# Router by VectorE's top-eight operations, token weights spread in two transfers, and a new order of steps

**Profile.** The page is one execution under the profiler, slowest core; times in us unless marked ns, Lnnn a source line. Parts: engine busy times, 40 slices in busy tenths (PEclk is TensorE's granted clock), DMA queues, the critical chain, the costliest instruction groups (busy, mean ns, idle before and its releaser), DMA issues.

```text
span 300.7 us, 4959 instructions; the slowest of 8 cores (298.1 to 300.7 us)
## 1 busy us (share of the span) xinstructions
PE 272.0 (90%) x1653; PEld 160.0 (53%) x1653; DVE 241.8 (80%) x573; ACT 202.0 (67%) x371; POOL 53.4 (18%) x70
## 2 busy tenths in 40 slices
PE   5499999998999999879666976999999999999995
PEld 2255555564555555446411545366666766665553
DVE  1469999998899999679998988579997777878652
ACT  1158999890689999996885386687856454745441
POOL 8200000005000000015653542401131032010000
PEclk9599999999999999999895796699999999999999
DMA  6999998000000000000000000064133606075530
GB/s 153 315 322 324 324 323 254 4 2 0 0 2 2 0 2 0 0 2 2 3 0 0 2 0 0 4 215 140 77 103 142 229 15 240 4 243 228 150 135 27
DMA packets 10633, 30.00 MB, mean 100 GB/s; under 512 B 2056, under 2 KB 5232, under 8 KB 9584
## 3 DMA queue, kind: packets, MB, share of 16 engines
q1 hardware_dynamic: 10608, 29.68, 30.0%
HBM read 27.98 MB, written 1.71 MB: 99 GB/s over the span
## 4 chain that ended last, share of the span: by engine, by line
PE 70%; DVE 14%; ACT 5%; issue 5%; DMA 3%; POOL 1%; SPq 0%; DVEq 0%; ACTq 0%; POOLq 0%
PE psX L1482 15%; PE psA L1292 9%; PE psF L1292 6%; PE psW L1292 6%; PE psX L1292 6%; DVE arena L499 4%; DMA arena<-in_x_dram 3%; PE psA L1426 3%; PE psW L1433 3%; PE psF L1391 2%; ACT arena L710 2%; PE psA L1265 2%; PE psW L1444 2%; PE psA L1467 2%; PE psX L1467 2%
## 5 line engine op out<-in xcount | busy, mean ns | idle before, releaser
L1482 PE MATMUL psX<-arena,w2f 128*128 128x392 f32 x128 | 48.8, 501 | 0.0
L710 ACT ACTIVATE arena<-arena 128x784 bf16<-128x784 f32 (+1 forms) x52 | 44.1, 848 | 0.4
L1246 DVE TENSOR_TENSOR arena<-arena 128x392 f32<-128x392 f32 x64 | 34.0, 567 | 6.3 <-DMA arena<-token_weights 2.7
L1292 PE MATMUL psA<-arena 128*128 128x392 f16 x144 | 27.2, 345 | 5.7 <-DVE arena L911 5.7
L869 ACT ACTIVATE arena<-psA,rwT 128x392 f32<-128x392 f32 x32 | 18.6, 583 | 15.9 <-PE psA L1469 15.9
L1482 PEld LDWEIGHTS psX<-arena,w2f 128*128 128x128 f32 x128 | 22.4, 190 | 11.0 <-issue 0.9
L706 ACT ACTIVATE arena<-arena 128x784 f16<-128x784 f32 (+1 forms) x34 | 27.5, 810 | 0.4
L813 ACT ACTIVATE arena<-arena,bh 128x1568 f32<-128x1568 f32 x16 | 24.9, 1596 | 2.7 <-DVE arena L499 1.7
L1292 PE MATMUL psX<-arena 128*128 128x392 f16 x144 | 25.8, 332 | 0.1
L1292 PE MATMUL psW<-arena 128*128 128x392 f16 x144 | 25.8, 332 | 0.0
L1292 PE MATMUL psF<-arena 128*128 128x392 f16 x144 | 25.8, 332 | 0.0
(11 more groups left out here) (212 smaller groups left out, 568.6 us busy)
## 6 DMA issues: line engine op xcount, KB each, us to landing
arena<-in_x_dram SPq DMA_DIRECT2D x16, 784.0 KB, 18.8
arena<-token_weights SPq DMA_DIRECT2D x8, 1568.0 KB, 7.9
out_dram<-arena SPq DMA_DIRECT2D x8, 196.0 KB, 7.7
arena<-in_L_conv_w_dram SPq DMA_DIRECT2D x2, 576.0 KB, 13.5
w1f<-in_L_ffn_w_dram SPq DMA_DIRECT2D x1, 512.0 KB, 17.1
w2f<-in_L_ffn_w_dram SPq DMA_DIRECT2D x1, 512.0 KB, 16.1
token_weights<-arena SPq DMA_DIRECT2D x8, 12.2 KB
bh<-in_L_attn_bh_dram SPq DMA_DIRECT2D x4, 0.1 KB
```

Source lines behind the costliest of these rows:

```text
L710: return a_.activation(squares, v, ACT.Square, accum_out=sums[:, 1, n:n + 1])
L1246: v_.tensor_tensor(weighed[:, v % WEIGHED_RING, :], hidden[:, v % HIDDEN_RING, :], spread[:, b % SPREAD_RING, j * HALF:(j + 1) * HALF], AL ...
L1292: ins = mm(dst[:, b, 0:HALF], cw[:, c, k * P:(k + 1) * P], pad[:, b * ROWS + k // 3:b * ROWS + k // 3 + ROWS, k % 3:k % 3 + SIDE], start=( ...
L1482: mm(acc[:, 0:HALF], w2f[:, j, :], weighed[:, v % WEIGHED_RING, :], start=False, stop=(j == EXPERTS - 1)).then_inc(s_down, 1)
```

**Starting point.**

| | before |
|---|---|
| median of the timed runs | 302.08 us (301.79 to 302.69) |
| profiled execution | 302.53 us, span of its slowest core 300.7 us |
| TensorE busy | 272.0 us (90%) |
| VectorE busy | 241.8 us (80%), 573 instructions |
| ScalarE busy | 202.0 us (67%) |
| GpSimd busy | 53.4 us (18%) |
| chain that ended last | TensorE 70%, VectorE 14%, ScalarE 5%, issue 5%, DMA 3% |
| spreading the token weights | 8 transfers, 1568.0 KB each, median 7.9 us from issue to landing |

**Task.**

```python
x = clip(batchnorm(conv3x3(sign(clip(batchnorm(conv3x3(sign(x), sign(w1))))), sign(w2)) + x))
t = tokens(x)                                  # (32, 784, 128)
n = layer_norm(t)
h = tanh(n @ Wt [:, :, None] + n @ Wx [:, None] + bh)
t = t + softmax(h @ Wa + ba, in a band of 32) @ n
n = layer_norm(t)
logits = n @ router_w.T                        # 8 experts
rw, re = top_k(softmax(logits), 2); rw = rw / rw.sum(-1)
moe = n
for e in range(8):
    y = gelu(n @ w1[e] + b1[e]) @ w2[e] + b2[e]
    moe = moe + combine[:, e:e+1] * y          # combine holds rw at re, else 0
out = t + moe
```

**Change tried.** Three things. The router: sixteen VectorE steps (maximum, first place of the maximum, mask, and again for the second) become top-eight maxima (`max`, one instruction for each of four token columns), the places of these (`max_index`, also four), a comparison of two places with the expert numbers, one product with 1 + tanh, and one sum; the factor 0.5 moves into `finish`. The spread of a group's weights is two transfers of four experts each, with a semaphore each, and `weigh` waits for the second one at its fifth expert. And ORDER is new from its first step on (the steps are the same, apart from the router's).

```diff
-ORDER, in part:
...
-    keep_rstd 1 0, put_queries 1 0, normalise 1 3, keep_probs 0 0, tanh 1 0, tanh 1 1, band 0 0, band 0 1, band
-    0 2, band 0 3, square_t1 0 0, tanh 1 2, tanh 1 3, band_max 0 0, band_max 0 1, band_max 0 2, exp 0 3,
-    band_max 0 3, subtract_max 0 0, subtract_max 0 1, subtract_max 0 2, score 1 1, score 1 2, keep_probs 0 1,
-    sum 0 0, sum 0 1, turn_probs 0 1, inverse 0 0, subtract_max 0 3, divide 0 0, scale_queries 1 0, turn_x2 0 0,
-    inverse 0 1, scale_keys 1 0, widen 0 0, add 1 0, add 1 1, add 1 2, add_values 0 0, keep_x2 0 0, high_x2 0 0,
-    divide 0 1, logits 0 0, weigh_values 0 1, tanh 1 4, tanh 1 5, gate 0 0, square_t1 0 1, turn_t1 0 1, score 1
-    3, score 1 4, turn_weights 0 0, copy_weights 0 0, score 1 5, add 1 3, widen 0 1, t1_sum 0 0, up 0 0, t1_rstd
-    0 0, t1_var 0 0, tanh 1 6, add 1 4, add 1 5, t1_normalise 0 0, add 1 6, keep_weights 0 0, residual 0 0, best
-    0 0, low_x2 0 0, up 0 1, best_hits 0 0, score 1 6, turn_x2 0 1, tanh 1 7, best_order 0 0, first_best 0 0,
-    best_one 0 0, keep_x2 0 1, mask_best 0 0, second 0 0, high_x2 0 1, score 1 7, turn_probs 0 2, add_values 0
-    1, second_hits 0 0, sum 0 2, logits 0 1, second_order 0 0, weigh_values 0 2, gap 0 0, first_second 0 0,
-    turn_scores 1 0, inverse 0 2, second_one 0 0, both 0 0, difference 0 0, keep_probs 0 2, keep_scores 1 0,
-    gelu 0 0, gelu 0 1, turn_t1 0 2, up 0 2, tilt 0 0, up 0 3, up 0 4, up 0 5, gate 0 1, sum 0 3, turn_weights 0
...
+ORDER, in part:
...
+    window_rstd 1 3, keys 1 0, tanh 1 2, spread_rstd 1 0, sum 0 0, sum 0 1, tanh 1 3, keep_probs 0 1, widen 0 0,
+    keep_warm 0 0, widen 0 1, subtract_max 0 2, inverse 0 0, band 0 3, inverse 0 1, divide 0 0, divide 0 1,
+    keep_x2 0 0, high_x2 0 0, scale_queries 1 0, scale_keys 1 0, turn_probs 0 0, band_max 0 3, tanh 1 4, gate 0
+    0, add 1 0, add 1 1, add_values 0 0, subtract_max 0 3, keep_warm 0 1, weigh_values 0 0, turn_probs 0 1, tanh
+    1 5, gelu 0 0, add 1 2, add 1 3, t1_rstd 0 0, t1_sum 0 0, t1_var 0 0, turn_t1 0 0, sum 0 2, score 1 0, score
+    1 1, score 1 2, t1_normalise 0 0, copy_weights 0 0, square_t1 0 1, turn_x2 0 0, add 1 4, score 1 3, inverse
+    0 2, logits 0 0, low_x2 0 0, up 0 0, up 0 1, top 0 0, gelu 0 1, weigh_values 0 1, turn_t1 0 1, keep_weights
+    0 0, gap 0 0, turn_weights 0 0, residual 0 0, top_index 0 0, sum 0 3, gelu 0 2, chosen 0 0, tilt 0 0, divide
+    0 2, add_values 0 1, tanh 1 6, tanh 1 7, keep_x2 0 1, weights 0 0, high_x2 0 1, score 1 4, add 1 5, up 0 2,
+    up 0 3, up 0 4, round_weights 0 0, score 1 5, score 1 6, turn_x2 0 1, inverse 0 3, rest_weights 0 0,
+    turn_probs 0 2, score 1 7, add 1 6, logits 0 1, t1_sum 0 1, up 0 5, t1_var 0 1, add 1 7, weigh_values 0 2,
+    gelu 0 3, keep_probs 0 2, t1_normalise 0 1, up 0 6, divide 0 3, gelu 0 4, residual 0 1, turn_scores 1 0,
+    low_x2 0 1, turn_t1 0 2, top 0 1, top_index 0 1, chosen 0 1, keep_scores 1 0, gate 0 1, square_t1 0 2, down
...
+PIECES = 2
...
@@ -248,7 +239,7 @@
         ones = sb("ones", [P, WIN])
         band01 = sb("band01", [TILE, WIN])
         edges = sb("edges", [TILE, NT, BAND])
-        rev = sb("rev", [TOK, LT, EXPERTS])
+        expert_no = sb("expert_no", [TOK, 2, EXPERTS])
         neg_half = sb("neg_half", [P, NT])
         wqk = sb("wqk", [P, 2, UNITS])
         wqkc = sb("wqkc", [P, 2, UNITS])
@@ -332,8 +323,13 @@
         cTh, at = shared(arena, at, [STACK, 2, HALF], F16)
         tw, at = shared(arena, at, [TOK, LT, STACK])
         tw_high, at = shared(arena, at, [TOK, LT * EXPERTS], F16)
-        rt, at = shared(arena, at, [TOK, 7, LT * EXPERTS])
-        rs, at = shared(arena, at, [TOK, 8, LT])
+        top, at = shared(arena, at, [TOK, LT, EXPERTS])
+        place, at = shared(arena, at, [TOK, LT, EXPERTS])
+        place = place.bitcast(U32)
+        chosen, at = shared(arena, at, [TOK, LT, 2, EXPERTS])
+        tilt, at = shared(arena, at, [TOK, LT, 2, EXPERTS])
+        gap, at = shared(arena, at, [TOK, LT, 2])
+        gate, at = shared(arena, at, [TOK, LT, 2])
         spread, at = shared(arena, at, [P, SPREAD_RING, HALF * EXPERTS])
         hidden, at = shared(arena, at, [P, HIDDEN_RING, HALF])
         weighed, at = shared(arena, at, [P, WEIGHED_RING, HALF])
@@ -429,7 +425,7 @@
         s_mm1 = sem("up_done")
         s_gelu = sem("gelu_done")
         s_put = sem("token_weights_stored")
-        s_spread = [sem(f"token_weights_spread_{k}") for k in range(SPREAD_RING)]
+        s_spread = [[sem(f"token_weights_{i}_spread_{k}") for k in range(SPREAD_RING)] for i in range(PIECES)]
         s_weighed = sem("hidden_weighed")
         s_down = sem("down_done")
         s_fin = sem("half_finished")
@@ -560,8 +556,10 @@
                 sp.wait_ge(s_put, 16 * (n + 1))
                 if n >= SPREAD_RING:
                     sp.wait_ge(s_weighed, EXPERTS * (n - SPREAD_RING + 1))
-                sp.dma_start(spread[:, n % SPREAD_RING, :], weights_d[n].rearrange("e t -> (e t)").unsqueeze(0)
-                             .to_broadcast([P, HALF * EXPERTS])).then_inc(s_spread[n % SPREAD_RING], 16)
+                for k in range(PIECES):
+                    e0, e1 = EXPERTS // PIECES * k, EXPERTS // PIECES * (k + 1)
+                    sp.dma_start(spread[:, n % SPREAD_RING, HALF * e0:HALF * e1], weights_d[n, e0:e1].rearrange("e t -> (e t)")
+                                 .unsqueeze(0).to_broadcast([P, HALF * (e1 - e0)])).then_inc(s_spread[k][n % SPREAD_RING], 16)
 
             def store(n):
                 b, j = n // QUAD, n % QUAD
@@ -606,7 +604,7 @@
             link(g_.affine_select(out=band01[:, :], in_=band01[:, :], compare_op=ALU.is_ge, fill=0.0,
                                   base=BACK - 1 + EDGE, pattern=[[-1, WIN]], channel_multiplier=1))
 
-            link(g_.iota(rev[:, :, :], pattern=[[0, LT], [-1, EXPERTS]], base=EXPERTS, channel_multiplier=0,
+            link(g_.iota(expert_no[:, :, :], pattern=[[0, 2], [1, EXPERTS]], base=0, channel_multiplier=0,
                          allow_small_or_imprecise_dtypes=True))
 
 
@@ -846,7 +844,7 @@
                     a_.activation(xhl[:, n % 2, 0:HALF], second[:, 0:HALF], ACT.Copy).then_inc(s_high, 1)
                 if name == "gate":
                     act.wait_ge(s_gap, n + 1)
-                    a_.activation(rs[:, 5, :], rs[:, 4, :], ACT.Tanh, scale=0.5).then_inc(s_gate, 1)
+                    a_.activation(gate, gap, ACT.Tanh, scale=0.5).then_inc(s_gate, 1)
                 if name == "copy_weights":
                     act.wait_ge(s_cwone, n + 1)
                     if n > 0:
@@ -1062,16 +1060,13 @@
             def after(*what):
                 dve.wait_ge(s_dve, made[what])
 
-            shape3 = [TOK, LT, EXPERTS]
-
             def tile3(v):
                 return v.rearrange("p (a e) -> p a e", e=EXPERTS)
 
-            def wide3(v):
-                return v.unsqueeze(2).to_broadcast(shape3)
-
-            hits, order, best_one, others, second_one, both, tilt = (rt[:, i, :] for i in range(7))
-            best, first_best, second_, first_second, gap, gate = (rs[:, i, :] for i in range(6))
+            shape4 = [TOK, LT, 2, EXPERTS]
+
+            def swapped(v):
+                return bass.AP(v.tensor, v.offset + 1, [v.ap[0], v.ap[1], [-1, 2]])
 
             def stage(name, b, j):
                 n = QUAD * b + j
@@ -1174,60 +1169,34 @@
                     dve.wait_ge(s_high, n + 1)
                     dve.wait_ge(s_x2T, n + 1)
                     v_.tensor_tensor(half_of(j, b), second[:, 0:HALF], half_of(j, b), ALU.add).then_inc(s_res, 1)
-                if name == "best":
+                if name == "top":
                     dve.wait_ge(s_logit, n + 1)
-                    make((name, n), v_.tensor_reduce(best, tile3(logits), AX_X, ALU.max))
-                if name == "best_hits":
-                    after("best", n)
-                    make((name, n), v_.tensor_tensor(tile3(hits), tile3(logits), wide3(best), ALU.is_ge))
-                if name == "best_order":
-                    after("best_hits", n)
-                    make((name, n), v_.tensor_tensor(tile3(order), tile3(hits), rev[:, :, :], ALU.mult))
-                if name == "first_best":
-                    after("best_order", n)
-                    make((name, n), v_.tensor_reduce(first_best, tile3(order), AX_X, ALU.max))
-                if name == "best_one":
-                    after("first_best", n)
-                    make((name, n), v_.tensor_tensor(tile3(best_one), tile3(order), wide3(first_best), ALU.is_equal))
-                if name == "mask_best":
-                    after("best_one", n)
-                    make((name, n), v_.scalar_tensor_tensor(others, best_one, LOWEST, logits, ALU.mult, ALU.add))
-                if name == "second":
-                    after("mask_best", n)
-                    make((name, n), v_.tensor_reduce(second_, tile3(others), AX_X, ALU.max))
-                if name == "second_hits":
```

(109 more changed lines are left out.)

40 lines of the change are left out of this document (5 added, 35 removed).

**Forecast.** TensorE was taken to bound the expert stage from 200 us, with nothing full on TensorE between 140 and 200 us. Router 1, split 0.5 and order 1 sum to 2.5 us off: 299.6 us, range 296.3 to 303.2.

**Effect.** Faster: a run takes 2.5% less time than it did.

The kernel takes 294.83 us after the change (median of 4 runs, 294.36 to 295.13), against 302.23 us before (median of 4), measured on the same chip. The ratio is 0.9754, 95% interval [0.9733, 0.9774]: 7.4 us less. Some executions of a kernel are in a slower state: the ratios leave them out, but the profile of the new order with one transfer is of one of them (308.11 us).

A forecast was written before the change was run, and what follows sets the result against it.

The forecast's parts named there:

- TensorE's idle and slow time at 140 to 200 us is what has time to give, and beside a full TensorE nothing is gained: Between 140 and 200 us TensorE idles 13.5 us and its clock is low; only there and the last microseconds give time.
- The new order fills idle and slow time, 1 us of the 13.5: At 140 to 200 us, five first expert products precede the last three score passes, filling 1 us of 13.5 us idle.
- The router's saving is worth 1 us, for the first two groups: Shorter dependent chain in the router, fifteen steps to five, shortens the path by about 1 us where TensorE waits.
- The split is worth 0.5 us, for the wait on transfers is 2.7 us, mostly at about 204 us: In the expert stage, first four experts weighed after half the data; 0.5 us, as TensorE had other work during the wait.
- Twelve instructions, 18 us: New router on VectorE: twelve instructions at 0.19 us each, 18 us against about 25 us, some 7 us saved.
- The order may delay the second half's scores, 304.5 us: At 140 to 180 us, later score passes idle TensorE and lengthen half clock, giving 304.5 us; slower had chance 0.22.

**Why the prediction was wrong in size.**

Forecast was 299.6 us, in 296.3 to 303.2, faster with 0.66. It was the sum of three terms: 1 us for the shorter router, 0.5 us for the split transfer and 1 us for the new order. Measured was 294.83 us against 302.23 us, 7.4 us less. The direction held; the size did not, by a factor of three.

**The main cause.** The gain is that of the new order up to the first down product (the first product of the sum that the expert stage adds to the output), together with the short router that it is written for. With the new code, in ratios to the time before: old order 1.0003; new order for the steps up to TensorE's second warm-up (the front) 0.9867, 4.1 us less than that; new order also for the values, routers and expert products between the score passes (the middle) 0.9768, another 3.0 us; new order for the expert stage too, the whole change, 0.9754, the last step inside the intervals. New router and split transfer in the old order gave 1.0003, so the new code does nothing alone. New front and middle with the old router and one transfer gave 1.0, and with the short router and one transfer 0.9798: in that order the router carries 6.1 us. One part works without new code: a single VectorE step moved in the kernel before gave 0.9906, 2.8 us less.

More of the gain is clock than idle time. On the slowest core TensorE's 1653 products took 266.4 us instead of 272.0, and its idle time fell from 28.7 to 27.0 us; the medians of the eight cores fell from 271.4 to 266.3 us and from 28.0 to 23.5 us.

**"TensorE's idle and slow time at 140 to 200 us is what has time to give, and beside a full TensorE nothing is gained": right.** TensorE's busy time there rose from 46.5 to 49.6 us and its clock from 0.88, 0.78, 0.74 to 0.91, 1.00, 1.00 in the three stretches. On the median core the first down product comes 10.6 us earlier, counted from TensorE's first product of layer normalisation, and from there to the end the kernel takes 97.5 us instead of 96.5. At 220 to 240 us TensorE is a little less full than before (18.80 of 20 us against 19.99).

**"The new order fills idle and slow time, 1 us of the 13.5": the step that failed.** It measured about 7 us with the new router in place (1.0003 against 0.9768). Two things were missed.

- Of the front's 4.1 us, 2.8 are a stall of VectorE that went away, and not idle time filled with expert products. In the kernel before, one `window_var` of four elements a partition took 2.90 us instead of 0.17 us beside a 3.05 us add of GpSimd, and ended with it. Moved behind the next add, with nothing else changed, it took the time from 303.19 to 300.38 us (ratio 0.9906). The trace before had it in its groups of VectorE: five such instructions with a mean of 721 ns, where the same operation on 98 partitions had 170. The Trainium skill, "SBUF — State Buffer", section "Who interferes with whom", says that VectorE and GpSimd share a port pair as an exclusive lock, that `tensor_scalar` can be among the VectorE operations that want it, and that the second to issue blocks until the first ends.
- The slow clock was seen (4.34 us busy at 0.50 in one stretch) but not priced as something that goes away with the wait ahead of it. With the stall, two stretches of 5 us behind it ran at 0.50 and 0.63; with the stall gone, at 1.00. So a stall of 2.7 us had made the logits 5.2 us later.

**"The router's saving is worth 1 us, for the first two groups": wrong as a term of its own.** In the old order the new router and the split together were worth nothing (1.0003): other groups' `add_values` and `t1_sum` stand between the router's steps and wait for TensorE and ScalarE, and for the first group those waits grew from 1.08 and 0.84 us to 1.71 and 1.40 us. In the new order of front and middle it is worth 6.1 us, more than its own VectorE time (25.0 us before, 16.6 us after, eight groups), as late weights leave TensorE idle (2.2 us on one wait of the slowest core) and then at half clock for 10 us. The old steps were written back to back in that order; another arrangement may lose less, and none was tried.

**"The split is worth 0.5 us, for the wait on transfers is 2.7 us, mostly at about 204 us": misread, and wrong in the kernel as changed.** VectorE's waits before, on the core that was read (us in total, times, longest):

```profile
DVE arena L1246 <- DMA arena<-token_weights: 2.7, 2, 2.4
```

The one of 2.4 us is at 288 us, near the end; the one at 204 us is 0.3 us. With new front and middle and the expert stage in its old order the split was worth 0.9 us (0.9768 against 0.9798, intervals overlap), so the 0.5 us was near by luck. In the new expert order one transfer costs about 8.9 us (1.0048 against 0.9754). There the first weighing comes 1.9 us later, and the weights of the next four groups are stored 1.2, 3.3, 4.8 and 6.2 us later. The next group's router stands behind weighings in that order, which would pass a wait on; this is argued from the order, and only part of the lag is seen as waits for transfers.

**"Twelve instructions, 18 us": nearly.** They are sixteen, since the four index searches are eight: a load of 74 ns and a search of 164 ns. Their sum is 16.6 us (3.1 + 4.7 + 2.4 for maxima, searches and loads, 1.3 + 1.8 + 1.8 + 1.5 for the other four). So 8.4 us were saved on VectorE instead of 7. The old steps start 0.22 us apart, a load and its search together 0.14 us.

**"The order may delay the second half's scores, 304.5 us": did not happen.** The last of them ends 54.0 us after TensorE's first product of layer normalisation instead of 60.6 us. But the new order is fragile: with router and transfer of before it takes 312.86 us.

What stays open is whether the new order of the expert stage gains anything. In the profiles the median core ends 2.5 us earlier with it, but the slowest ones are alike (293.4 and 293.0 us), and the ratios, 0.9754 and 0.9768, are within the intervals. After the change the two slowest cores wait 4.8 and 4.3 us for the weights of the last group and the others 2.5 us at most, so there the slowest cores lose time against the others; why storing those weights took 3.9 us there, and not the usual 1.4 to 1.5 us, was not tested.
